# Mixer stage of a graph layer: both layer norms' reciprocal square roots move from GpSimd's power to Newton steps on VectorE

## The diff under test

Both norms of the mixer close with the helper that the experts use: behind the aggregation VectorE computes 1/sqrt(variance + epsilon) for the block's 7 columns by a bit-trick start and three Newton steps, 11 small linked instructions, each waiting for the one before. GpSimd's add and power, the semaphores between the two engines and VectorE's waits for them go; so does the special order of the first block's gathers. The other places that use GpSimd's power are not touched.

```diff
--- before.py
+++ after.py
@@ -712,7 +712,6 @@
 
     HC = H // KC
     AHEAD = BL + 4
-    EARLY = 4
     LATE = {b: [] for b in range(BL)}
     for j in range(BL):
         LATE[2 + j * (BL - 2) // BL].append(j)
@@ -747,11 +746,10 @@
         p_y = f.ps("p_y", [P, 2, 512])
         qxn_in, x_in, stored = f.sems("qxn_in", 2), f.sems("x_in", 2), f.sems("stored", 2)
         (w_in, t_s, a_s, yx_s, x1_s, xT_s, xTc_s, h_s, hT_s, y_s, o_s, gn_s, sum2_s, norm2_s, a_link, st1_link,
-         st2_link, var1_s, rstd1_s, var2_s, rstd2_s, pool_link, be1_s, ready) = (
+         st2_link, be1_s, ready) = (
              f.sem(s) for s in (
                  "w_in", "t", "a", "yx", "x1", "xT", "xTc", "h", "hT", "y", "o", "gn", "sum2", "norm2", "a_link",
-                 "st1_link", "st2_link", "var1", "rstd1", "var2", "rstd2", "pool_link", "be1",
-                 "ready"))
+                 "st1_link", "st2_link", "be1", "ready"))
         off_link, as_s = f.sem("off_link"), f.sem("as")
         ring_in, gat, kept = f.sems("ring_in", GM), r.mix_gat, f.sems("kept", GM)
         block = f.block()
@@ -861,11 +859,9 @@
                 dve.wait_ge(yx_s, n + 1)
                 last = stats1.take(u, b, y[:, u, b, :])
                 if b == BL - 1:
-                    stats1.hand_over(dve, Link(dve, st1_link, i, 1), r.hold, u, last, var1_s)
+                    stats1.close(dve, Link(dve, st1_link, i, 13), r.hold, u, last)
 
             def normal1(n, u, b, i):
-                if b == 0:
-                    dve.wait_ge(rstd1_s, i + 1)
                 nc.vector.tensor_scalar(x1[:, b, :], y[:, u, b, :], stats1.mean(u, b), stats1.scale(u, b),
                                         ALU.subtract, ALU.mult).then_inc(x1_s, 1)
 
@@ -885,18 +881,15 @@
                 dve.wait_ge(sum2_s, n + 1)
                 last = stats2.take(u, b, o[:, u, b, :])
                 if b == BL - 1:
-                    stats2.hand_over(dve, Link(dve, st2_link, i, 1), r.hold, u, last, var2_s)
+                    stats2.close(dve, Link(dve, st2_link, i, 13), r.hold, u, last)
 
             def normal2(n, u, b, blocks):
 
-                if b == 0:
-                    dve.wait_ge(var2_s, blocks)
                 nc.vector.scalar_tensor_tensor(o[:, u, b, :], o[:, u, b, :], stats2.mean(u, b), vec[:, 2, :],
                                                ALU.subtract, ALU.mult).then_inc(norm2_s, 1)
 
             def finish(n, u, b, blocks, arrived):
                 if b == 0:
-                    dve.wait_ge(rstd2_s, blocks)
                     dve.wait_ge(x_in[u], arrived * 16)
                     dve.sem_inc(r.hold, 1)
                 dve.wait_ge(norm2_s, n + 1)
@@ -972,25 +965,11 @@
                     nc.gpsimd.indirect_dma_start(slot[k][:, j, :], None, t["d_h"][:, :],
                                                  bass.IndirectOffsetOnAxis(sring[:, k, j:j + 1], 0)).then_inc(gat[k], 16)
 
-            def close(stats, var_s, rstd_s, n, i, u):
-
-                pool.wait_ge(var_s, i + 1)
-                stats.pool_close(Link(pool, pool_link, n, 1), u, r.power, rstd_s)
-
             def body(i, u, turn):
                 for b in range(BL):
-                    if since(i, 1) or b >= EARLY:
-                        gather(i, u, turn, b)
-                    if since(i, 1) and b == 1:
-                        close(stats2, var2_s, rstd2_s, 2 * i, i - 1, 1 - u)
-                    if b == 4 and (not isinstance(i, int) or i + 1 < NB):
-                        close(stats1, var1_s, rstd1_s, 2 * i + 1, i + 1, 1 - u)
-
-            for b in range(EARLY):
-                gather(0, 0, 0, b)
-            close(stats1, var1_s, rstd1_s, 0, 0, 0)
+                    gather(i, u, turn, b)
+
             run(pool, NB, 2, body, tail=2)
-            close(stats2, var2_s, rstd2_s, 2 * NB - 1, NB - 1, (NB - 1) % 2)
 
         @block.scalar
         def _(act):
```

## What the kernel has to compute

```python
def layer_norm(x, g, b):
    mu = jnp.mean(x, axis=-1, keepdims=True)
    var = jnp.var(x, axis=-1, keepdims=True)
    return (x - mu) * jax.lax.rsqrt(var + EPS_LN) * g + b
...
t = jnp.einsum('nlhd,nhmd,nlh->nlhm', q, kv, z)
t = t.reshape(n, f, c)
x1 = layer_norm(t + x, ln1_g, ln1_b)
h = jax.nn.gelu(jnp.einsum('nfc,oc->nfo', x1, W1) + b1, approximate=False)
y = jnp.einsum('nfc,oc->nfo', h, W2) + b2
return layer_norm(y + x1, ln2_g, ln2_b)
```

## Baseline

| | |
|---|---|
| median of 3 runs | 4891.74 us (4889.82 to 4892.05) |
| the profiled execution: its own time, its span | 4880.73 us, 4879.3 us |
| busy share over the span: PE, DVE, ACT, POOL | 80%, 79%, 34%, 42% |
| mixer, 517.6 to 963.0 us of the span (445.4 us): busy PE, DVE, ACT, POOL | 311.58, 325.80, 96.55, 349.00 us |
| the same stretch: granted TensorE clock, DMA share, GB/s | 0.81, 0.81, 280 |

### One profiled run, no edit

One profiled execution on the slowest core, in us unless ns is written; L12 is line 12 of the kernel. 1 busy time (PEld: TensorE's weight loads), 2 busy tenths in 40 slices (PEclk: granted clock), 3 DMA queues, 4 the chain that ended last, 5 costly groups with the idle time before them and its releaser, 6 DMA issues. The chain is left out here.

```text
span 4879.3 us, 91841 instructions
## 1 busy us (share of the span) xinstructions
PE 3895.4 (80%) x19784; PEld 2733.1 (56%) x19784; DVE 3864.5 (79%) x8125; ACT 1638.3 (34%) x4513; POOL 2041.1 (42%) x2276
## 2 busy tenths in 40 slices
PE   5997766657888888888777268888888877799999
PEld 4886655523444443444333145666666657688887
DVE  5664777678988888989897989999999999344444
ACT  2332222245655555656565400000000002222222
POOL 3555677767776767676773000000000026122212
PEclk8998788779988888988897589999999985899999
DMA  4667788879998989899896056766655544111111
GB/s 164 234 205 243 236 302 276 282 253 320 292 316 268 321 275 308 293 299 302 290 316 220 0 175 207 207 198 191 181 174 169 162 133 144 60 39 38 36 39 37
DMA packets 449763, 1000.74 MB, mean 205 GB/s; under 512 B 84834, under 2 KB 294046, under 8 KB 449094
## 3 DMA queue, kind: packets, MB, share of 16 engines
q1 hardware_dynamic: 373602, 785.22, 48.2%
q0 software_dynamic: 75312, 212.14, 14.8%
q10 hardware_dynamic: 564, 0.26, 0.0%
HBM read 670.18 MB, written 327.22 MB: 204 GB/s over the span
## 5 line engine op out<-in xcount | busy, mean ns | idle before, releaser
L1215 POOL DMA_INDIRECT edge_ex<-d_h,score_sring x1225 | 1166.2, 952 | 462.2 <-issue 438.3
L1655 PE MATMUL sum_p_o<-sum_x,sum_mm 128*128 128x264 f32 x3936 | 997.3, 397 | 174.9 <-DVE sum_x L1625 156.2
L1655 PEld LDWEIGHTS sum_p_o<-sum_x,sum_mm 128*128 128x128 f32 x3936 | 708.4, 190 | 463.9 <-issue 367.3
L1381 PE MATMUL score_p_hd<-score_hw,score_mt 128*128 128x264 bf16 x4704 | 766.6, 306 | 209.0 <-ACT score_pr L1314 203.2
L1240 DVE TENSOR_TENSOR score_pr<-score_rel,score_p_hd 128x512 f32<-128x512 f32 x980 | 669.6, 683 | 131.0 <-PE score_p_hd L1381 57.1
L1381 PEld LDWEIGHTS score_p_hd<-score_hw,score_mt 128*128 128x128 bf16 x4704 | 435.5, 105 | 510.2 <-issue 253.4
L1308 ACT ACTIVATE score_rel<-score_p_enc 128x512 f32<-128x512 f32 x980 | 585.2, 598 | 202.6 <-PE score_p_enc L1370 199.0
L1764 POOL TENSOR_TENSOR acc_acc<-acc_acc,edge_ex 128x256 f32 (+1 forms) x98 | 78.8, 836 | 1363.2 <-DVE acc_acc L1722 1363.2
L1625 DVE TENSOR_TENSOR sum_x<-sum_hg,edge_ex 128x1024 f32 x492 | 599.2, 1218 | 5.5 <-SPq L1583 3.2
L1247 DVE TENSOR_REDUCE score_red<-score_pr 128x16 f32<-128x528 f32 x784 | 544.6, 695 | 0.0
L1370 PE MATMUL score_p_enc<-score_ew,score_ea 36*128 36x256 bf16 x1960 | 418.1, 297 | 118.9 <-DVE score_mt L1232 58.2
(11 more groups left out here) (262 smaller groups left out, 5205.7 us busy)
## 6 DMA issues: line engine op xcount, KB each, us to landing
sum_hg<-d_g SPq DMA_DIRECT2D x392, 528.0 KB, 3.6
d_g<-edge_ex SPq DMA_DIRECT2D x217, 924.0 KB, 12.4
score_hw<-d_hw SPq DMA_DIRECT2D x392, 198.0 KB
score_dl<-d_loc SPq DMA_DIRECT2D x98, 320.0 KB
edge_ex<-d_h,score_sring POOLq DMA_INDIRECT x1225
d_hw<-node_hsp SPq DMA_DIRECT2D x14, 1386.0 KB, 7.7
score_hwx<-d_hw SPq DMA_DIRECT2D x98, 198.0 KB
node_x<-in_x SPq DMA_DIRECT2D x16, 896.0 KB, 5.9
```

Source lines behind the costliest of these rows:

```text
L1215: nc.gpsimd.indirect_dma_start(hg[:, k, j, :], None, t["d_h"][:, :], bass.IndirectOffsetOnAxis(sring[:, k, j:j + 1], 0)).then_inc(gat[k], 16)
L1381: last = nc.tensor.matmul(p_hd[:, v, k, 0:CX], mt[:, z, e:e + P], table, start=(part == 0), stop=(part == 2))
L1655: last = nc.tensor.matmul(p_o[:, u, 0:CX], mm[:, v, k, :], x[:, v, k, :], start=(k == 0), stop=(k == GT - 1))
```

## Expected

GpSimd's in-order stream was taken to bound the mixer stage. Blocks falling from 34.3 to 30.7 us save 14 x 3.6 = 50 us, plus a few microseconds at the start: 4840 us predicted, range 4822 to 4866.

## On the chip

Run time went down by 0.85%.

The kernel after takes 4851.81 us (median of 5 runs, 4836.85 to 4858.72), against 4890.23 us before (5 runs, 4889.22 to 4892.05): a ratio of 0.9915, 95% interval 0.9903 to 0.9928. It is faster, by about 40 us. The profiled execution took 4851.81 us, with a span of 4850.4 us.

What follows compares the result with a forecast made beforehand.

Steps and rivals of the forecast that it cites:

- GpSimd as the bound: Mixer stage: GpSimd's in-order stream sets the pace, and VectorE idles 8.6 us a block at the closings until GpSimd's queue is done.
- way to the other side: Mixer block: transfers or spill order hold 34.3 us, 28 chains of 2.2 us come on top, 4950 us; slower had chance 0.03.
- The size of a closing on GpSimd: GpSimd's mixer stream: two closings removed a block, each 1.51 us of power plus about half a microsecond, about 4 us together.
- The size of a chain on VectorE: VectorE in the mixer: two Newton chains added a block, 2.25 us each for 7 columns, 4.5 us together.
- The block before: Mixer block before the change: 34.3 us over 13 blocks, of which VectorE needs 25.7 us without its waits.
- The two ends of the stage: Mixer's start: a few microseconds less, since GpSimd no longer waits 26.9 us for the first statistics.
- the two engines level: Mixer block after: GpSimd needs 30.3 us and VectorE 30.2 us, neither stops the other, and friction makes it 30.7 us.
- what the mixer saves: Whole kernel: the mixer's 14 x 3.6 = 50 us, and a few at its start, were taken as the kernel's saving.

## Review

### Why the prediction was right

**The main cause.** GpSimd's stream had become shorter. In the kernel before it issued 343 gathers at 1.25 us and more and, between them, 28 closings of 1.72 us each; VectorE waited 112.1 us for 26 of those. The stage cannot end before the last gather has landed: the next stage started 16.0 us behind the start of that gather before and 18.0 us behind it after. That gather started at 990.5 us before and at 942.3 us after, 48.2 us earlier, and the next stage started 46.2 us earlier. When GpSimd was given the same powers again, into scratch and with nobody waiting for them, the last gather fell back to 973.1 us, the next stage to a start at 988.7 us, and the kernel took 4886.0 us, against 4851.8 us after and 4890.2 us before. So the powers alone are 28.4 of the stage's 46.2 us; the other 17.8 us were kept, in a kernel where GpSimd also waits for no statistics at the start.

**GpSimd as the bound: right.** The prediction read this from GpSimd's gaps of 0.3 us without a releaser and its waits at the start only. When VectorE computed all Newton chains in the kernel before, with GpSimd's part left as it was, some 71 us of added work cost 12 us: it went into idle time. The prediction's way to the other side, that transfers or the order of the stores hold the block at 34.3 us and the chains come on top, fell as well: the block came down to 32.9 us.

**The size of a closing on GpSimd: too large.** It was put at 2 us, and the timeline has 1.72 us from the gather before to the gather behind, less a gather's own 1.25 us. GpSimd alone needs 35.4 - 2 x 1.72 = 32.0 us a block, not 30.3 us.

**The size of a chain on VectorE: too small.** It was taken over from a chain on 2 columns, at 2.2 to 2.25 us. On 7 columns, with the overlap that is lost at its two ends, it holds VectorE up for 2.4 to 2.6 us.

**The block before: averaged over the wrong blocks.** The 34.3 us were the mean of all 13 distances, the short ones of the start among them; a block in the middle took 35.4 us. VectorE without its waits (8.2 us there) needed 27.2 us, not 25.7 us. With two chains that is some 32 us, plus about 2 us at every second block, where its loop turns. The measured block after is 32.9 us, where 30.7 us was predicted: 2.5 us saved and not 3.6 us.

**The two ends of the stage: forecast at a few microseconds, and worth as much as the error above.** At the last first-norm aggregation the kernel after is 28.2 us ahead (911.5 against 939.7 us); the other 18 us come behind it, where the kernel before had still 51 us of gathers to issue and the kernel after 31 us. The sum for GpSimd is: 28 x 1.72 = 48.2 us of closings less, 26.9 us of waiting for the first statistics less, and about 26 us more of waiting for free ring slots (eight gaps of 0.8 to 14.3 us, less the 0.3 us that every gather has), since it is now ahead of VectorE. So the start's wait was not won; it turned into a wait for slots. The two errors, in the middle and at the ends, cancelled: 46 us in the stage, where 50 and a few had been forecast. That the total came so near the forecast is luck in this part; the middle alone, at 2.5 us a block, would have given 14 x 2.5 = 35 us.

**What it is bound by now.** VectorE. The prediction had the two engines level, neither stopping the other; in fact VectorE waits for nobody and GpSimd waits for slots. With one Newton step fewer the block fell from 32.9 to 31.6 us and the next stage started 8.5 us earlier. GpSimd lies close behind, at about 32 us a block: in that kernel the last gather came only 6.0 us earlier, though VectorE was done 17.3 us earlier.

**Behind the mixer a part was given back.** The measured gain is about 40 us and the stage's is 46 us. The prediction counted what the mixer saves as what the kernel saves; this step missed by 6 to 8 us. The edge-score stage, whose code is the same, took 1637.7 and 1644.1 us in two traces of the kernel before and 1653.4 and 1651.7 us in two of the kernel after. All four other kernels with Newton chains in VectorE's mixer loop have 1650.0 to 1656.8 us as well, also the one that reached the stage later than the kernel before. So the earlier start alone does not explain it, and whether it comes from where VectorE's longer program puts the later loops in memory or from something else was not tried. A part of it is scatter between executions, of 6 us between two traces of one kernel.

### What to carry to other kernels

Small work on an in-order engine that also issues transfers costs its place in that stream even when nobody waits for its result: price it by the distance of the transfers around it, and look at the stage's last transfer to see what it is worth. Take block times from the middle of a stage, and price its start and its end apart, since a ring of buffers lets two engines drift and the debt is paid at the end. When an engine is freed, the new bound can lie within a few per cent of it, here 32.9 against 32.0 us a block, and the gain is the distance to that bound.

### What the runs showed of the hardware

VectorE's loop in the mixer stalls for 1.6 to 2.2 us at each turn once it holds Newton chains. The timeline of the kernel after, at a turn:

```profile
628.61 0.46 DVE L896 SCALAR_TENSOR_TENSOR mix_o<-mix_o,mix_two_rstd,mix_x 128x256 f32<-128x256 f32 x1
631.28 0.41 DVE L865 TENSOR_SCALAR mix_x<-mix_y,mix_one_mv,mix_one_rstd 128x256 f32<-128x256 f32 x1 [2.22 <-issue]
```

The instruction queue tells the same. The DMA view of 560 to 900 us, the kernel before:

```profile
q14 instruction: 6, 0.05, 0.0%
```

and after (packets, MB, share):

```profile
q14 instruction: 26, 0.21, 0.2%
```

From 626 us on these come as five packets of 8 KiB in each turn of 65.7 us, where the kernel before fetched nothing on this queue between 630 and 936 us. The view does not name the engine that the queue serves. The same stalls stand in all four kernels that were tried with chains in the loop, also in the one with half as many (1.6 to 1.8 us), so half the added code is enough. The Trainium skill, "Runtime: NRT & Kernel Launch", section "Instruction fetch mechanics", says that a taken branch whose target is no longer in the engine's two-page instruction window has to fetch it first. The trace agrees in kind, with 26 packets against 6 and 2 us at the turn; how long the loop is in instructions was not measured. The cost here is four stalls, 7.3 us in all, in the waits of the kernel after, which are on VectorE's path.
